# Constant products on TensorE: from lumps to short groups behind the steps' signals

### What does this kernel compute?

```python
x = x + tanh(g_xattn[0]) * L0_xattn(layernorm(x), ctx)     # ternary weights, int8 activations
x = x + tanh(g_ffn[0])   * L0_ffn(layernorm(x))            # 8 experts, top 2
x = x + tanh(g_xattn[1]) * L1_xattn(layernorm(x), ctx)     # 8 heads
x = x + tanh(g_ffn[1])   * L1_ffn(layernorm(x))            # 8 gated experts, top 2
x = x + tanh(g_xattn[2]) * L2_xattn(layernorm(x), ctx)     # 16 heads, norm before and after
x = x + tanh(g_ffn[2])   * L2_ffn(layernorm(x))            # 8 experts, top 2
# layer 3, attention: top 32 of 361 scores for each head and row, mean over 4 heads
scores = (x @ Wq) @ (ctx @ Wk).T / sqrt(32)
topv, topi = top_k(scores, 32)
attn_mean = scatter(softmax(topv), topi).mean(heads)
c_t = attn_mean @ (ctx @ Wv)
z = film(layernorm(x), c_t, W_film_in)                     # scale and shift
y = film(irfft(rfft(z) * rfft(K)), c_t, W_film_out)        # long convolution
h = x + y
x = x + tanh(g_xattn[3]) * layernorm(h + gelu(layernorm(h) @ W1 + b1) @ W2 + b2)
# layer 3, feed-forward: int8 activations, ternary weights
x = x + tanh(g_ffn[3]) * bitlinear(silu(bitlinear(x, w_gate)) * bitlinear(x, w_up), w_down)
```

### What was edited?

The constant products are split up. Each group now stands behind a wait for a signal of the steps that TensorE waits for: the variance and the root of a row norm, the exponentials and the reciprocal of an attention, every step of the odd head in the top-k, the multiplications of the convolution, the steps of the quantization. In all stages made by `matmul_stage` that need a norm, 18 products are issued, also where there were none. The numbers change too: in the top-k 2 x 60 become 2 x 84, in `attention` 12 become 24, in `layer_norm` without a transposed output 28 become 40, behind the forward transform 20 become 34, in the last stage 14 and 40 become 24 and 50.

```diff
--- before.py
+++ after.py
@@ -188,7 +188,12 @@
                     turn_over(c, pe, turns[i], i % BANKS)
                 for need in needs.get(i, ()):
                     if need in NORMS:
-                        pe.wait_ge(normed, NORMS.index(need) + 1)
+                        n = NORMS.index(need) + 1
+                        pe.wait_ge(var_ready, n)
+                        turn_over(c, pe, 8, i % BANKS)
+                        pe.wait_ge(std_ready, n)
+                        turn_over(c, pe, 10, i % BANKS)
+                        pe.wait_ge(normed, n)
                     else:
                         pe.wait_ge(*was_taken(need))
                 bank = c.psum[:, i % BANKS, :]
@@ -331,14 +336,23 @@
                         act.activation(out, ps, ACT.Identity, scale=gain[:, 0:1], bias=bias[:, 0:1])\
                            .then_inc(act_took, 1)
 
+        def turn_beside(pe):
+            turn_over(c, pe, 10)
+            pe.wait_ge(var_ready, 1)
+            turn_over(c, pe, 8)
+            pe.wait_ge(std_ready, 1)
+            turn_over(c, pe, 10)
+
         if dst_t is None:
             @block.tensor
             def _(pe):
-                turn_over(c, pe, 28)
+                turn_beside(pe)
+                pe.wait_ge(normed, rows)
+                turn_over(c, pe, 12)
         else:
             @block.tensor
             def _(pe):
-                turn_over(c, pe, 28)
+                turn_beside(pe)
                 for t, (lo, hi, k) in enumerate(turns):
                     for b in range(lo, hi):
                         pe.wait_ge(normed, b + 1)
@@ -1509,7 +1523,11 @@
                         last = pe.matmul(c.psum[0:rows, MIXED, lo:hi], lhs, rhs, start=start, stop=stop)
                     last.then_inc(filled, 1)
                 if p == TO_TURN:
-                    turn_over(c, pe, 12, TURNED)
+                    for n in range(2):
+                        pe.wait_ge(exp_ready, n + 1)
+                        turn_over(c, pe, 8, TURNED)
+                    pe.wait_ge(inverted, 1)
+                    turn_over(c, pe, 8, TURNED)
                 if TO_TURN <= p < PAIRS + TO_TURN:
                     turn(p - TO_TURN)
                 if p == TO_MIX and filler is not None:
@@ -1932,6 +1950,7 @@
 
     H, R = 4, 4
     RING_X = 2
+    STEPS = 1 + 2 * (R - 1)
     score_banks = (0, 1, 6, 7)
     MEAN = 2
     with c.stage("l3_topk", "chain_even", "chain_odd", "scores", "replaced", "peak", "exp", "selected", "weighed",
@@ -1957,7 +1976,9 @@
                           start=False, stop=True, tile_position=(32 * h, 0)).then_inc(scores, 1)
             for h in range(H):
                 if h % 2 == 0:
-                    turn_over(c, pe, 60, 3)
+                    for n in range(STEPS):
+                        pe.wait_ge(linked_odd, h // 2 * STEPS + n + 1)
+                        turn_over(c, pe, 12, 3)
 
                 pe.wait_ge(weighed, h + 1)
                 for n, (lo, w) in enumerate(CHUNKS):
@@ -2084,7 +2105,12 @@
             pe.wait_ge(filmed, 1)
             pe.matmul(c.psum[0:NF, 4, 0:D], fwd_re[0:S, :], a.z, start=True, stop=True)
             pe.matmul(c.psum[0:NF, 5, 0:D], fwd_im[0:S, :], a.z, start=True, stop=True).then_inc(forward, 1)
-            turn_over(c, pe, 20, 7)
+            turn_over(c, pe, 8, 7)
+            pe.wait_ge(linked, 4)
+            turn_over(c, pe, 6, 7)
+            for n in range(4):
+                pe.wait_ge(multiplied, n + 1)
+                turn_over(c, pe, 5, 7)
             pe.wait_ge(summed, 1)
             pe.matmul(c.psum[0:S, 6, 0:D], inv_re[0:NF, 0:S], yf[:, 0, :], start=True, stop=False)
             pe.matmul(c.psum[0:S, 6, 0:D], inv_im[0:NF, 0:S], yf[:, 1, :], start=False, stop=True).then_inc(inverse, 1)
@@ -2201,7 +2227,7 @@
 
     def output_bias(dve, link):
         link(dve.tensor_tensor(rows, rows, c.row("L3_xattn_b2")[0:S], ALU.add))
-    matmul_stage(c, "l3_ffn", tiles, norms=[(rows, a.z)], needs=needs, func=ACT.Gelu, spare=output_bias, then=ACT.Sqrt, turns={0: 28, len(tiles) - 1: 6})
+    matmul_stage(c, "l3_ffn", tiles, norms=[(rows, a.z)], needs=needs, func=ACT.Gelu, spare=output_bias, then=ACT.Sqrt, turns={0: 12, len(tiles) - 1: 6})
     layer_norm(c, "l3_ln_out", c.xn, c.xn, into=(gate, "L3_xattn_g_norm_out", "L3_xattn_b_norm_out"))
 
 
@@ -2288,7 +2314,10 @@
 
         @block.tensor
         def _(pe):
-            turn_over(c, pe, 14)
+            turn_over(c, pe, 4)
+            for n in range(4):
+                pe.wait_ge(linked, n + 1)
+                turn_over(c, pe, 5)
             pe.wait_ge(quantized, 1)
             for k in range(KD):
                 last = pe.transpose(c.psum[:, 7, :].bitcast(BF16)[:, k * P:k * P + S], x_q[:, k * P:(k + 1) * P],
@@ -2301,7 +2330,13 @@
                         last = pe.matmul(c.psum[0:S, base + n, :], x_qt[:, k, :], w[:, k, n * BANK:(n + 1) * BANK],
                                          start=(k == 0), stop=(k == KD - 1))
                 last.then_inc(signal, 1)
-            turn_over(c, pe, 40, 5)
+            pe.wait_ge(gate_act, 1)
+            turn_over(c, pe, 12, 5)
+            for n in range(6, 9):
+                pe.wait_ge(linked, n)
+                turn_over(c, pe, 10, 5)
+            pe.wait_ge(shifted, 1)
+            turn_over(c, pe, 8, 5)
             pe.wait_ge(hidden, 1)
             for k in range(NF2):
                 last = pe.transpose(c.psum[:, 4, :].bitcast(BF16)[:, k * P:k * P + S], h_q[:, k * P:(k + 1) * P],
```

### Where does the old version spend its time?

One profiled execution on the slowest core, in us unless ns is written; L12 is line 12 of the kernel. 1 busy time (PEld: TensorE's weight loads), 2 busy tenths in 40 slices (PEclk: granted clock), 3 DMA queues, 4 the chain that ended last, 5 costly groups with the idle time before them and its releaser, 6 DMA issues. The chain is left out here.

```text
span 497.7 us, 7275 instructions; the slowest of 8 cores (477.7 to 497.7 us)
## 1 busy us (share of the span) xinstructions
PE 381.0 (77%) x2383; PEld 270.7 (54%) x2383; DVE 314.0 (63%) x1199; ACT 220.0 (44%) x486; POOL 62.7 (13%) x52
## 2 busy tenths in 40 slices
PE   0265482599667989889988899999889777677963
PEld 0011151388427878763556899732556664664843
DVE  4478876389784599979075697539555354925053
ACT  1377994388533946724351410242444243221522
POOL 2034408595000000000000000000000000500000
PEclk9999757599975999999999899999959887677698
DMA  8890050220368657564000039995000000000000
GB/s 200 245 284 23 0 207 0 68 102 1 80 260 263 266 187 279 192 262 182 0 1 1 1 127 319 342 353 210 1 1 1 2 0 3 0 2 0 1 1 9
DMA packets 6296, 55.70 MB, mean 112 GB/s; under 512 B 1090, under 2 KB 2290, under 8 KB 3058
## 3 DMA queue, kind: packets, MB, share of 16 engines
q1 hardware_dynamic: 6114, 55.18, 33.0%
q10 hardware_dynamic: 144, 0.05, 0.0%
HBM read 55.13 MB, written 0.10 MB: 111 GB/s over the span
## 5 line engine op out<-in xcount | busy, mean ns | idle before, releaser
L1249 PEld LDWEIGHTS psum<-xn_t,slots 128*128 128x128 f32 x544 | 68.4, 203 | 1.6
L1249 PE MATMUL psum<-xn_t,slots 128*128 128x100 f32 x544 | 68.4, 286 | 0.0
L1265 PE MATMUL psum<-slots,work 128*100 128x256 f32 x208 | 50.9, 387 | 7.7 <-ACT work L1302 2.3
L149 PE MATMUL psum<-ones_b,ident_b 128*128 128x128 bf16 x498 | 40.0, 248 | 11.6 <-PEq L90 11.6
L149 PEld LDWEIGHTS psum<-ones_b,ident_b 128*128 128x128 bf16 x498 | 36.6, 113 | 18.3 <-issue 17.0
L1917 DVE SCALAR_TENSOR_TENSOR work<-work 128x128 f32<-128x128 f32 x200 | 43.3, 285 | 0.1
L1265 PEld LDWEIGHTS psum<-slots,work 128*100 128x100 f32 x208 | 33.1, 170 | 18.2 <-issue 4.4
L529 PE MATMUL psum<-work 128*128 128x361 bf16 x96 | 31.9, 463 | 14.1 <-DVE work L475 12.8
L261 ACT ACT_TABLE_LOAD x20 | 25.7, 1283 | 20.8 <-PEq L90 19.5
L1609 ACT ACTIVATE work<-psum 128x100 f32<-128x100 f32 (+5 forms) x41 | 17.1, 420 | 33.2 <-PE psum L201 32.3
L529 PEld LDWEIGHTS psum<-work 128*128 128x128 bf16 x96 | 10.7, 120 | 34.0 <-issue 17.7
(11 more groups left out here) (381 smaller groups left out, 799.8 us busy)
## 6 DMA issues: line engine op xcount, KB each, us to landing
slots<-in_f_experts SPq DMA_DIRECT2D x8, 2048.0 KB, 10.4
slots<-in_f_experts SPq DMA_DIRECT2D x8, 1536.0 KB, 7.8
slots<-in_l SPq DMA_DIRECT2D x2, 2048.0 KB, 13.0
slots<-in_f SPq DMA_DIRECT2D x2, 2048.0 KB, 12.9
slots<-in_l SPq DMA_DIRECT2D x1, 4074.0 KB, 22.4
slots<-in_w SPq DMA_DIRECT2D x1, 3072.0 KB, 15.4
ctx_all_t<-in_l SPq DMA_DIRECT2D x1, 2496.0 KB, 10.0
rows<-in_rows SPq DMA_DIRECT2D x1, 1572.5 KB
```

Source lines behind the costliest of these rows:

```text
L149: pe.matmul(c.psum[:, bank, 0:P], c.ident_b[:, :], c.ones_b[:, :], start=True, stop=True)
L1249: last = pe.matmul(c.psum[:, bank, j * S:(j + 1) * S], w[:, k, (f0 + j) * P:(f0 + j + 1) * P], c.xn_t[:, k, :], start=(k == 0), stop=(k == ...
L1265: last = pe.matmul(c.psum[0:S, 6 + e % 2, 0:D], h[:, u % RING_H, j, :], w_down[:, f0 + j, :], start=(f0 + j == 0), stop=(f0 + j == FT - 1))
```

### How fast was the old version?

| what | before |
|---|---|
| three runs, us | 496.13, 537.22, 495.43 |
| median, us | 496.13 |
| profiled execution, us | 499.44 |
| span of its slowest core (5), us | 497.7 |
| PE busy | 381.0 us, 77% |
| DVE busy | 314.0 us, 63% |
| ACT busy | 220.0 us, 44% |
| L149, the constant products | 498 in the records, 40.0 us |
| mean granted clock, core 5 | 0.882 |

### What did the forecast say?

The prediction took TensorE's granted clock to set its time at several stages of layers 2 and 3. About 6 us gained against 4 added gave net -2, and a little more: 493 us, range 485 to 500.

### Faster or slower?

Faster: a run takes 1.5% less time than it did.

| | before | after |
|---|---|---|
| median of 12 runs, us | 497.89 | 495.65 |
| lowest, us | 495.43 | 487.05 |
| median without the executions at 530 us and above (one before, two after), us | 497.31 | 494.63 |
| ratio after : before | | 0.9852, 95% interval 0.9802 to 0.9901 |
| profiled execution, us | 499.44 | 498.30 |

What follows compares the result with a forecast made beforehand.

Steps and rivals of the forecast that it cites:

- The amount from layer 3: Layer 3's attention and feed-forward: full clock could reach 8 to 9 us; about two thirds, 6 us, expected.
- the cost: Added products on the chain: 3.3 us in three projection stages, 1.0 in two attention stages together, sum +4.3 us.
- two norms without a transposed output: Norms keeping 28 products and getting 12 more beside VectorE's gain and gate; no separate time given.
- A little more if the attention of layer 2 also keeps its clock: Layer 2's attention: a possible small extra gain beyond the net -2 us, leading to 493 us; no separate size.
- The norms keep 28: Row norms: the number of constant products stays 28; no gain or cost entered for them.
- The reason given: Top-k: one lump of 60 left TensorE idle; 12 products behind each of seven steps cover them all.
- strongest way to the slower side: Clock falls at the same gaps, other engines' copies; only 4 to 5 us of added products remain: 501 us; no separate chance.

### Why was the prediction right in direction, and what its sum missed?

The forecast was 493 us against 496.13, a gain of 0.6%, in a range 485 to 500. Measured was a ratio of 0.9852, a gain of 1.5%; between the medians of all executions but the three at 530 us and above, 497.31 and 494.63, it is 0.5%. Which of the two is taken decides whether the forecast was short by half or met; that it came so near is partly luck, as its parts show.

**The main cause.** The change adds constant products in TensorE's waits and spreads them over these waits, and with them TensorE spends less time at half clock: from the projections of layer 1 to the end 18.6 us on the median core, 56.0 before. Over the same stretch the median core takes 262.9 us and not 273.1. Within one execution the relation is the same: before, the core with 59.4 us at half clock took 273.3 us there and the one with 29.5 took 259.9, so 0.45 us for each; after, 42.5 and 12.2 us at half clock go with 273.2 and 260.0, 0.43 for each. A straight line through all eight cores gives 0.42 before and 0.43 after. At 0.42 the 37.4 us less at half clock are worth about 15.7 us, an estimate, of which the added products take back some 4; 10.2 were measured. The granted clock is either 1.2 or 2.4 GHz: 28 constant products took 3.15 us at half and 1.72 at full, and their starts lie 106 to 107 and 55 to 56 ns apart. The Trainium skill ("TensorE: Matmul & The Clock Gate", section "Wait — 56ns, not 53.3ns?") gives 107 and 56 ns for products of this width back to back; the trace agrees.

**The amount from layer 3 came out, for another reason.** The forecast took the slowest core, which ran FiLM and the inner feed-forward at half clock, summed 8 to 9 us for them and the short products around them, and took two thirds of it, 6 us, because some gaps stay unfilled. Measured, as medians of the cores: FiLM and convolution 14.9 to 11.9, inner feed-forward 14.7 to 12.6, the second half of the top-k 14.9 to 13.9, together 6.1. But where a stretch had stood at half clock and no longer did, all of it was gained (15.2 to 11.9, 16.0 to 12.6 and 14.9 to 13.9, together 7.7); the medians moved by less because three of the eight cores had the full clock in FiLM and three in the inner feed-forward already. That both ways give 6 is luck. The eight FiLM products, estimated at 3.4 us at full clock, took 3.68; at half clock their starts lay 0.85 us apart, but the clock came back during the last of them, so that all eight took 5.84.

**Right in sum, wrong in its parts: the cost.** Forecast was 3.3 us for the 18 products in three projection stages and 1.0 for the attentions. The stages of layers 1 and 2 got 0.72 us longer each, not 1.1, since part of the products falls into a wait for ScalarE's copies; that of layer 3 costs 0.8, seen when they were taken out (8.5 to 7.7 us); beside the changed kernel's full clock it cancelled, 8.5 us before and after. The attention of layer 1 got 0.67 longer where its clock stayed full, and 1.3 or more on the four cores where it now fell. The first half of the top-k got 0.3 longer. Missed was the last norm, 2.03 to 2.85 us: the forecast spoke of two norms without a transposed output, and there are three. In the last one the 12 products behind the norm have nothing beside them, and the barrier waits. The first 28 and these 12 end at 462.25, and ScalarE's next stage starts at 462.51, though the norm itself was done at 461.33:

```profile
459.70 2.55 PE L149 MATMUL psum<-ones_b,ident_b 128*128 128x128 bf16 x40 [1.02 <-PEq L90]
...
460.91 0.42 DVE L294 TENSOR_SCALAR xn<-x,ln_mv,ln_rstd 100x256 f32<-100x256 f32 x1
...
462.51 1.28 ACT L266 ACT_TABLE_LOAD   x1 [1.84 <-PEq L90]
```

(core 0 after; its TensorE, VectorE and ScalarE rows). Where VectorE still had gain and gate to do, the other two stages of this kind did not move.

**The step that failed.** "A little more if the attention of layer 2 also keeps its clock" was the whole weight given to everything ahead of layer 3, and the split of the norms' products was put at nothing ("The norms keep 28"). That part measured 7.2 us on the median core, more than layer 3's: attention of layer 2 34.9 to 32.2, its feed-forward 18.4 to 15.4, the experts of layer 1 50.2 to 48.6. With the groups in the stages of one row norm as the only change, the kernel took 490.6 us, a ratio of 0.9877, and its median core 485.1 us against 491.0. With the attentions' 24 products as the only change, booked as a cost of up to 0.8 us each, the median core took 484.8 against 491.6: the experts stood at 48.6 us on all eight cores, on one of eight before, and layer 2's attention at 30.9 to 32.1 on six, before on one. Twelve products that delay their own stage by 0.7 us can save 1.6 to 4 in what follows, and only the cost is in the rows of the stage. The two do not add up: with norms, top-k, convolution and last stage changed, median cores took 481.7 us without and 481.9 with the attentions' products, and 483.2 with the projections' 18 on top. In that company the attentions' products no more than pay for themselves, and the forecast was right to book the projections' as a cost.

**The reason given was also wrong in part.** The forecast argued that products behind each of the top-k's steps cover the wait where a lump runs out, and that this keeps the clock for FiLM. With groups in top-k and convolution alone the kernel took 494.6 us, a ratio of 0.9963, the median core 489.2 us against 491.0, with FiLM still at 15 us on five cores: on core 3 the clock was full through the groups and fell right behind them, where TensorE waits for ScalarE's copies. That is the forecast's own strongest way to the slower side, and there it came true. With the changed kernel's numbers in lumps it took 491.8 us, 0.9887 (0.9825 to 0.9948), the median core 484.2 against 483.2 in groups, with FiLM at 11.9 us on six of eight cores. So larger numbers bring most of the gain without any placement. Placement with the same number is not idle either. It is worth 1.1 us in the last stage (16.7 us in lumps, 15.6 in groups). And with the 28 products of two norms merely split into 10, 8 and 10, the experts of layer 1 came out at 48.6 to 48.7 us on 8 of 16 cores in two executions, and on 1 of 16 where they stood in lumps.

**Why the metric gained less than the median core.** The median core of an execution went from 491.0 to 483.2 us, over all executions under 505 us, and the slowest core's time from 497.3 to 494.6. Every core runs the same stretches either at full or at half clock, as it happens: after, FiLM and convolution took 11.9 us on six cores and 15.2 or 15.3 on two, layer 2's attention 30.9, 33.6 or 35.1. One core of eight that meets several of them sets the time, as the one at 496.5 us did beside seven at 478 to 485. In ten executions of the changed kernel eight cores of 80 took over 490 us, but they lay in seven of the ten. The Trainium skill ("TensorE: Matmul & The Clock Gate", section "Part 1: The HAM clock gate (the "warmup" mystery)") says that the clock's monitor runs freely and is not reset when a kernel starts, so that the same kernel varies from run to run; the eight cores here, equal programs on data of equal shape, agree with that.

Open remains how much each piece earns beside the others. One execution per kernel was traced, and that is not enough: of two kernels that are the same program up to the top-k, one had layer 2's attention at 30.9 to 32.1 us on six cores and the other on two. The feed-forward of layer 2 took 17.0 us with the norm groups alone, 17.8 with the attentions alone, 15.4 with everything.

### What carries over to other kernels?

Where TensorE's waits are short and many, ask in each stage what the granted clock is and what it would be worth downstream, and count products added in front of a wait both as their cost in place and as a bet on later stages; the two lie in different rows. Test number and placement apart, with the number held, before crediting either, and test a piece both alone and beside the others, since here two pieces worth 6 us each alone were not worth 12 together. When the metric is the slowest of eight cores whose clocks fall differently, compare stretches over all cores, and compare the median cores of several executions before believing one trace: the one execution traced of one kernel here had a median core of 487.3 us, the other four 481.0 to 482.9.

### What did the runs show of the hardware that was not expected?

- The clock falls even though TensorE is rather busy. On core 5 before, it was busy 2.67 us of the 4.00 between 438 and 442 us, and the stretch after that had 0.50.
- It comes and goes in the same stretch on different cores: the attention of layer 2 took 30.9, 33.6 and 35.1 us in one execution.
- 24 constant products at full clock lengthen a stage by 0.67 us though 12 took 0.84 and 24 took 1.51: the added twelve are paid in full, 56 ns each, when they stand directly between real ones.
- A microsecond at half clock cost a core 0.42 us before and 0.43 after in this chain of short steps (a line through the eight cores; 0.30 to 0.47 in the six other kernels), although TensorE waited for others in much of it.
